# A mixture-of-experts tower on one core: both expert products in four 64x64 tiles of the array, with b2 added in the accumulator

**Profiler page.** The page is one execution under the profiler, slowest core; times in us unless marked ns, Lnnn a source line. Parts: engine busy times, 40 slices in busy tenths (PEclk is TensorE's granted clock), DMA queues, the critical chain, the costliest instruction groups (busy, mean ns, idle before and its releaser), DMA issues.

```text
span 211.6 us, 2796 instructions
## 1 busy us (share of the span) xinstructions
PE 180.6 (85%) x932; PEld 87.7 (41%) x932; DVE 114.6 (54%) x287; ACT 93.7 (44%) x222; POOL 36.5 (17%) x50
## 2 busy tenths in 40 slices
...
GB/s 157 38 110 162 104 70 134 139 6 2 3 3 80 239 251 17 3 0 9 158 251 177 36 0 3 83 213 251 47 39 3 77 253 247 43 8 0 0 0 36
DMA packets 18488, 18.26 MB, mean 86 GB/s; under 512 B 8738, under 2 KB 14796, under 8 KB 18473
## 3 DMA queue, kind: packets, MB, share of 16 engines
...
HBM read 17.12 MB, written 0.96 MB: 85 GB/s over the span
## 4 chain that ended last, share of the span: by engine, by line
PE 49%; SPq 13%; issue 12%; DVE 8%; DMA 8%; POOL 3%; ACT 3%; POOLq 1%; DVEq 0%
PE z L949 16%; PE y L958 14%; DMA gate_all<-gates_dram 4%; SPq L365 3%; DMA gate_last<-in_L_ffn_gate_w_dram 3%; PE z L852 3%; SPq L361 3%; PE a L893 3%; SPq L332 3%; PE a L884 2%; PE z L835 2%; PE a L899 2%; PE a L914 1%; DMA gates_dram<-gates_t 1%; ACT hid L465 1%
## 5 line engine op out<-in xcount | busy, mean ns | idle before, releaser
L465 ACT ACTIVATE hid<-z 128x375 f32<-128x375 f32 x128 | 54.6, 483 | 45.4 <-PE z L949 45.4
L949 PE MATMUL z<-xg,w_s 64*128 64x375 f32 x256 | 57.1, 527 | 0.0
L958 PE MATMUL y<-hid,w_s 128*64 128x375 f32 x256 | 54.4, 503 | 1.3 <-ACT hid L465 1.3
L783 DVE TENSOR_TENSOR xg<-xa_t,gate_all 128x375 f32<-128x375 f32 x64 | 34.3, 547 | 24.2 <-PE z L949 16.8
L949 PEld LDWEIGHTS z<-xg,w_s 64*128 64x128 f32 x256 | 20.1, 187 | 33.1 <-ACT hid L465 28.0
L958 PEld LDWEIGHTS y<-hid,w_s 128*64 128x64 f32 x256 | 12.8, 135 | 28.4 <-ACT hid L465 21.9
L524 POOL TENSOR_TENSOR stat_F<-stat_F,minus_half 125x6 f32<-125x6 f32 x4 | 5.8, 1446 | 71.5 <-DVE stat_F L586 71.5
L852 PE MATMUL z<-buf_a,conv_w 125*125 125x128 f32 x60 | 11.5, 375 | 3.3 <-DVE conv_w L633 3.3
L706 DVE SCALAR_TENSOR_TENSOR attn<-a,causal_cap 125x125 f32<-125x125 f32 (+1 forms) x16 | 5.3, 351 | 14.2 <-PE a L884 13.4
L852 PEld LDWEIGHTS z<-buf_a,conv_w 125*125 125x125 f32 x60 | 11.0, 283 | 3.6 <-DVE conv_w L633 3.4
L524 POOL TENSOR_TENSOR stat_A<-stat_A,minus_half 125x6 f32<-125x6 f32 x4 | 5.8, 1441 | 38.5 <-DVE stat_A L586 38.4
...
## 6 DMA issues: line engine op xcount, KB each, us to landing
...
```

The lines of the kernel that those rows point to most:

```text
L465: act.activation(hid[:, n % HID, b], z[e % 2][b][:, 0:TO], ACT.Relu).then_inc(hid_ready.sem, 1)
L783: nc.vector.tensor_tensor(xg[:, n % XG], xa_t[g % 2][:], gate_all[:, e], ALU.mult).then_inc(xg_ready.sem, 1)
L949: mm(z[e % 2][b][:, 0:TO], w1_s[f, e, :], xg[f, n % XG], start=True, stop=True).then_inc(z_done.sem, 1)
L958: ins = mm(y[g % 2][b * D:(b + 1) * D, 0:TO], w2_s[:, e, :], hid[:, (E * g + e) % HID, b], start=e == 0, stop=e == E - 1)
```

**Starting point.**

| | us |
|---|---|
| median of 3 runs | 211.48 (211.18 to 211.57) |
| the profiled execution, its own time | 213.57 |
| its span, first to last instruction | 211.6 |
| PE busy | 180.6 (85%) |
| DVE busy | 114.6 (54%) |
| ACT busy | 93.7 (44%) |
| POOL busy | 36.5 (17%) |
| first `in` (in0.0) begins | 72.25 |
| last `out` (out3.15) begins | 200.53 |

**Computes.**

```
h = h + attn(layernorm(h))
h = h + ffn(layernorm(h))

# ffn, for its input x of (8, 375, 64); E = 16 experts, F = 128, top 2
gate_logits = x @ gate_w + gate_b
topk_vals, topk_idx = top_k(gate_logits, 2);  topk_w = softmax(topk_vals)
h = relu(einsum('bsh,ehf->bsef', x, w1) + b1)
expert_out = einsum('bsef,efh->bseh', h, w2) + b2
moe = sum over the two chosen of topk_w * expert_out
y = x + moe
return (y - mean(y)) / sqrt(var(y) + EPS) * gamma + beta
```

**Modification.**

- **`in`**: the 128 columns of w1 are split in two halves h. An expert's first product is four products of 64 rows by 64 columns: batch b picks the half of the rows, h the half of the columns. It writes the same two banks of `z` as before and signals once instead of twice.
- **relu**: the two banks of a pair are now one tensor `z_pair`, and one instruction of 128x750 takes both batches.
- **`out`**: the 128 rows of w2 are split into halves h. It is four products of 64 by 64: h picks the half of the rows, b the half of the columns. The two halves h are added up in two banks, `y0` and `y1`, in every group.
- **Stage F**: `y_t` has two halves; ACT copies `y0`, DVE copies `y1` (new step F.0 on DVE); F.1 turns both, six products instead of three, which add up in `a1` instead of `y`. Since both banks of `y` are in use for each group, `out` of the next group waits until both copies are made. A`g`.2, which writes `a1`, waits for the F.2 of group g-2; F.1 waits for the gates of the next group to have left `a1`.
- **b2**: steps S.3, S.4, A.13 and `y_base` go. SP reads the gates of the group once more from DRAM, as 16 rows for each batch into `gate_rows` (two transfers, ahead of the fourth piece of `gate_all`), and a new step `b` on PE, once a group, multiplies them by b2 and adds into `y0` and `y1`. `xn2` has three buffers now and is added in F.2. POOL clears `b2_s` and `gate_rows` at the start.
- **Order**: all five lists of `plan` except SP's are written anew.

Line numbers of the changed kernel differ: `in` is line 934, `out` 947, `b` 955, relu 468, the F.1 product 915.

```diff
-        z = [[bank("z00"), bank("z01")], [bank("z10"), bank("z11")]]
+        z_pair = [ctx.enter_context(nc.psum_tensor(f"z{i}", [P, PAIR, 512], F32)) for i in range(2)]
+        z = [[pair[:, b] for b in range(PAIR)] for pair in z_pair]
...
-                T0.0 T0.1 S0.8 T1.0 T0.2 S0.1 T0.3 S0.2 T0.4 T1.1 T2.0 S0.4 T0.5 T1.2 T2.1 T3.0 T2.2 T1.3 A0.0 A0.1
+                T0.0 T0.1 T1.0 S0.8 S0.1 T0.2 S0.2 T2.0 T0.3 T0.4 T1.1 T2.1 T1.2 T2.2 T0.5 T1.3 T3.0 T2.3 T1.4 T2.4
...
                     for k, (e0, e1) in enumerate(zip(CHUNKS, CHUNKS[1:] + [E])):
+                        if k == ROWS_AT:
...
+                            for b in range(PAIR):
+                                sp.dma_start(gate_rows[b * D:b * D + E, g % 2, :], gates_dram[g, b])\
+                                    .then_inc(gate_rows_in.sem, 16)
...
-                    act.copy(y_t[:], y[g % 2][:, 0:TO]).then_inc(yt_ready.sem, 1)
+                    act.copy(y_t[:, 0], y[0][:, 0:TO]).then_inc(yt_ready.sem, 1)
...
-                for b in range(PAIR):
-                    act.wait_ge(z_done.sem, z_done.after(g, PAIR * e + b + 1))
-                    act.activation(hid[:, n % HID, b], z[e % 2][b][:, 0:TO], ACT.Relu).then_inc(hid_ready.sem, 1)
+                act.wait_ge(z_done.sem, n + 1)
+                act.activation(hid[:, n % HID], z_pair[e % 2][:, :, 0:TO], ACT.Relu).then_inc(hid_ready.sem, 1)
...
+                if s == 0:
+                    dve.wait_ge(y_added.sem, y_added.after(g, E))
+                    nc.vector.tensor_copy(y_t[:, 1], y[1][:, 0:TO]).then_inc(yt_ready.sem, 1)
...
-                        pe.wait_ge(y_base_ready.sem, y_base_ready.after(g - 1, 1))
+                        pe.wait_ge(xat_ready.sem, xat_ready.after(g - 1, 1))
...
+                        if g >= 2:
+                            pe.wait_ge(ln_cent["F"].sem, ln_cent["F"].after(g - 2, 1))
...
-                elif s == 13:
-                    pe.wait_ge(gates_t_ready.sem, gates_t_ready.after(g, 1))
-                    mm(a0[0:TOK, 0:NJ * D], gates_t[:], b2_diag[:].rearrange("p j d -> p (j d)"),
-                       start=True, stop=True).then_inc(b2_done.sem, 1)
...
-                    pe.wait_ge(yt_ready.sem, yt_ready.after(g, 1))
+                    pe.wait_ge(gates_t_ready.sem, gates_t_ready.after(min(g + 1, NG - 1), 1))
+                    pe.wait_ge(yt_ready.sem, yt_ready.after(g, 2))
                     for r in range(NR):
-                        ins = mm(y[g % 2][0:TOK, r * P:(r + 1) * P], y_t[:, r * TOK:(r + 1) * TOK], centring[:],
-                                 start=True, stop=True)
+                        for h in range(2):
+                            ins = mm(a1[0:TOK, r * P:(r + 1) * P], y_t[:, h, r * TOK:(r + 1) * TOK], centring[:],
+                                     start=h == 0, stop=h == 1)
...
-                    mm(z[e % 2][b][:, 0:TO], w1_s[f, e, :], xg[f, n % XG], start=True, stop=True).then_inc(z_done.sem, 1)
+                    for h in range(2):
+                        q = slice(h * D, (h + 1) * D)
+                        ins = mm(z[e % 2][b][q, 0:TO], w1_s[f, e, q], xg[f, n % XG], start=True, stop=True)
+                ins.then_inc(z_done.sem, 1)
...
-                if g >= 2 and e == 0:
-                    pe.wait_ge(ln_cent["F"].sem, ln_cent["F"].after(g - 2, 1))
+                if g and e == 0:
+                    pe.wait_ge(yt_ready.sem, yt_ready.after(g - 1, 2))
+                for h in range(2):
+                    q = slice(h * D, (h + 1) * D)
+                    for b in range(PAIR):
+                        ins = mm(y[h][b * D:(b + 1) * D, 0:TO], w2_s[q, e, :], hid[q, (E * g + e) % HID, b],
+                                 start=e == 0, stop=e == E - 1)
+                ins.then_inc(y_added.sem, 1)
+
+            def bias_out(g, _):
+                pe.wait_ge(gate_rows_in.sem, gate_rows_in.after(g, PAIR))
                 for b in range(PAIR):
-                    ins = mm(y[g % 2][b * D:(b + 1) * D, 0:TO], w2_s[:, e, :], hid[:, (E * g + e) % HID, b],
-                             start=e == 0, stop=e == E - 1)
...
+                    f = slice(b * D, (b + 1) * D)
+                    ins = mm(y[b][f, 0:TO], b2_s[f, :], gate_rows[f, g % 2], start=False, stop=False)
+                ins.then_inc(b2_added.sem, 1)
```

More of the change, by code:

```diff
@@ L20 @@
 CHUNKS = [0, 1, 2, 4, 6, 8, 10, 12, 14]
+ROWS_AT = 3
 ROW = 768
@@ L97, in audio_tower @@
         w2_s = sb("w2_s", [F, E, D])
-        b2_s = sb("b2_s", [E, D])
-        rep6 = sb("rep6", [E, NJ, E])
-        own_tile = sb("own_tile", [NJ * E, NJ])
-        b2_mean = sb("b2_mean", [NJ * E, 1])
-        b2_cent = sb("b2_cent", [NJ * E, D])
-        b2_diag = sb("b2_diag", [NJ * E, NJ, D])
+        b2_s = sb("b2_s", [P, D])
+        gate_rows = sb("gate_rows", [P, 2, TO])
         gamma_b = sb("gamma_b", [TOK, 1, D])
@@ L125, in audio_tower @@
         h2 = [sb(f"h2_{i}", [TOK, NJ, D]) for i in range(3)]
-        xn2 = sb("xn2", [TOK, NJ, D])
+        xn2 = [sb(f"xn2_{i}", [TOK, NJ, D]) for i in range(3)]
         xa = sb("xa", [TOK, NJ, D])
@@ L134, in audio_tower @@
         gates_t = sb("gates_t", [NJ * E, TOK])
-        y_base = [sb(f"y_base{i}", [TOK, NJ, D]) for i in range(2)]
         gates_dram = nc.dram_tensor("gates_dram", [NG, PAIR, E, TO], F32)
@@ L178, in audio_tower @@
         blanked = sem("blanked")
+        b2_blank = sem("b2_blank")
         const_pool = sem("const_pool")
@@ new lines, in audio_tower @@
+                A0.0 A0.1 T3.1 A0.2 T1.5 A0.3 A0.4 T3.2 A0.5 T2.5 T3.3 A0.8 A0.9 A1.0 T3.4 A1.1 A0.12 A1.2 A1.3
+                T3.5 A1.4 in0.0 in0.1 A1.5 out0.0 in0.2 out0.1 in0.3 out0.2 in0.4 out0.3 b0.0 in0.5 out0.4 in0.6
+                A1.8 out0.5 in0.7 A1.9 A2.0 out0.6 in0.8 A2.1 out0.7 in0.9 out0.8 in0.10 out0.9 in0.11 out0.10
+                A1.12 in0.12 out0.11 in0.13 out0.12 in0.14 out0.13 in0.15 out0.14 out0.15 F0.1 in1.0 in1.1 A2.2
+                out1.0 in1.2 out1.1 A2.3 out1.2 in1.3 A2.4 out1.3 in1.4 A2.5 b1.0 in1.5 out1.4 in1.6 out1.5 in1.7
@@ new lines, in audio_tower @@
+                out1.6 in1.8 out1.7 in1.9 out1.8 A2.8 in1.10 out1.9 A2.9 A3.0 out1.10 in1.11 A3.1 in1.12 out1.11
+                in1.13 out1.12 in1.14 out1.13 in1.15 out1.14 A2.12 out1.15 F1.1 A3.2 A3.3 A3.4 in2.0 in2.1 A3.5
+                out2.0 in2.2 out2.1 in2.3 out2.2 in2.4 out2.3 in2.5 b2.0 in2.6 out2.4 A3.8 out2.5 in2.7 A3.9 out2.6
+                in2.8 out2.7 in2.9 out2.8 in2.10 out2.9 in2.11 out2.10 in2.12 out2.11 in2.13 A3.12 out2.12 in2.14
+                out2.13 in2.15 out2.14 out2.15 F2.1 in3.0 in3.1 out3.0 in3.2 out3.1 in3.3 out3.2 in3.4 out3.3 in3.5
@@ L296, in walk @@
             for step in plan[engine].split():
-                kind, (g, s) = step.rstrip("0123456789."), step.lstrip("STAFXgateinou").split(".")
+                kind, (g, s) = step.rstrip("0123456789."), step.lstrip("STAFXbgateinou").split(".")
                 stages[kind](int(g), int(s))
```

123 lines of the change are left out of this document (46 added, 77 removed).

**Estimate beforehand.** PE was taken as the bound in the expert groups (busy 125.56 of 129.15 us). Terms summed to -6.9: profiled 213.57 to 206.7, or 204.6 in the median, range 199 to 210 (whole range 198 to 213).

**Outcome.** Run time went down by 3.8%.

The changed kernel took 203.73 us in the median (202.54 to 206.17, 4 runs), the kernel before 211.44 beside it, so 7.7 us less. The ratio, which leaves out the slow run of 206.17, is 0.962, 95% interval 0.957 to 0.966. The forecast was 204.6 (198 to 213). The profiled execution took 203.51 us with a span of 201.27.

A forecast was written before the change was run, and what follows sets the result against it.

The forecast's parts named there:

- The rule weighed in the prediction: On PE, weights load under running products only if those use other rows; four-tile products would still wait for weights.
- The new waits, 16.1: All new PE waits from the first `in` to the last `out`, mostly at group changes, low clock included: +16.1 us.
- One of the signs of being wrong: Forecast wrong if PE's idle time between first `in` and last `out` is far from 13 us.
- copies: PE waits for the copies of y ahead of F.1 at three group changes: 0.65 each, +1.95 us.
- first seam: PE waits from group 0 to 1, for `xg`, F0.2 and a mask: +2.6 us, 1.7 of it at A2.2.
- clock: PE's clock falls after idle time at the last two group changes: 2.5 and 1.0, +3.5 us.
- the terms -22.4 and +3.0: 64 experts each save 0.35 us on PE (-22.4); 20 places keep a 0.15 change of shape (+3.0).
- First `in` and end: First `in` at 71.5 against 72.25, -0.7 us (bounds 69.5 and 73.5); longer F3.1 and copy at the end, +0.8.
- Two tiles at a time: Rival: only two of four tiles run together, a product takes 1.27, 285 us; chance 0.05.
- a gap that stays: Rival: weights wait for the running product anyway, steps stay at 0.79 and 0.83, 221 us; chance 0.09.
- The seams that give it all back: Rival: clock falls at all three group changes, first `in` at 73.5, products take 0.64; 212 us, chance 0.15.
- The shorter seams: Rival: no fall of the clock at group changes, first `in` at 69.5; 199 us or less, chance 0.06.

The follow-up runs named there:

- e1: Changed kernel with `in` back to two products of 64x128, `out` still in four 64x64 tiles; ratio 1.054 to the kernel before.
- e2: Kernel before with only `in` in four 64x64 tiles, `out` still two products of 128x64; ratio 0.988 to the kernel before.
- e7: Kernel before, tiles unchanged, with PE's order in group 3 as two `in`, then two `out`; ratio 0.984 to the kernel before.
- after2: The changed kernel run once more, unchanged; 204.18 us, ratio 0.971 to the kernel before.
- e5: Changed kernel with two masks earlier on DVE and unread products in PE's waits between groups 1 and 2; ratio 0.957 to the kernel before.
- e12: Changed kernel with F.1 output in y[0], engine and SP orders rearranged, eleven unread products ahead of the first `in`; 191.04 us beside 210.47 for the kernel before.

**Why the prediction was right, and where it wasn't.**

- **Products.** 0.63 and 1.26 as forecast; e1, e2 and e7 show that the reason is the one given. This carries the result. The rule weighed in the prediction (the Trainium skill, "TensorE: Matmul & The Clock Gate", part 3, the mechanism) would have kept 0.79 to 0.83: the row at 155.20 contradicts it, since the loads go into rows in which products run. The same section names a second case in which a load may lie under running products, the background weight buffer; the row fits that. The page "TensorEngine Tiling (Array Packing)" of the Trainium skill, key properties, says that changing the mode drains TensorE, and e7 agrees, with 0.35 for two changes.
- **The new waits, 16.1, were over-sized.** This is the term that failed. Measured are 8.5 of idle time and some 1.9 of low clock (A3.4 and two `in`, 0.9 each), 10.4 in all. One of the signs of being wrong came with it: idle time of 8.6 and not about 13. By part: copies 2.28 (forecast 1.95); first seam 0.63 behind the copies (2.6); second 3.58 (3.8); third 2.03 (3.05); A1.8 and A3.8 none (1.2); clock 1.9 at one seam (3.5 at two). The worst is A2.2 at the first seam, 0.29 instead of 1.7: I let in1.0 start with the first `xg`, but F0.1 (1.47) stood ahead of it, and the third `xg`, behind which F0.2 stands on DVE, came 2.3 after the first (98.38 and 100.70) and not 2.9 as in the earlier trace rows.
- **The rest of the work saved less than forecast.** PE's busy time in the stretch fell by 16.0 (125.56 to 109.59, with the 0.55 at the ends that the window cuts off), where my terms give 19.5 and the low clock takes 1.9 of it back: 1.6 are missing. I added up PE's time by line, from the start of each record to the start of the next and without idle time. The expert products had 102.9 before; with `b` they have 88.4 after, 0.9 of it low clock. That is 15.4 less, where 22.4 - 3.0 - 2.5 forecast 16.9. So most of what is missing, 1.5, lies in the terms -22.4 and +3.0: an expert took 1.61 on average before and not 1.62 (0.8 for 64), and for the other 0.7 the changes to other shapes would have cost more than the 0.15 a place that I took. Of the rest, A.13 is as forecast (2.5), F.1 costs 2.0 (2.2), and A.2 to A.4 fell by 1.7 where A1.3 and A1.4 were to give 2.3.
- **First `in` and end.** 71.91 instead of 72.25 (forecast -0.7): one execution can't show that, since after2 has 68.64 and e5, with the same list ahead of it, 67.87, both below my bound of 69.5. Behind the start of the last `out` there are 0.95 more (11.61 against 10.66), forecast 0.8.
- **The sum.** It forecast -6.9 between the profiled executions, and there it was -10.1 (213.57 to 203.51). The difference is mainly the waits, 5.7 less than forecast, against the 1.6 that the work saved less. In the medians it is -7.7, and that is near my number partly by chance: the profiled execution of before lay 2.1 above its median, that of after at its own.
- **The rivals.** Two tiles at a time and a gap that stays were ruled out by the pace of 1.26. The seams that give it all back were half true: they cost 10 us, and e12, whose stretch is 6.9 us shorter with 2.3 of idle time left, shows that some two thirds of that could be had. The shorter seams came, but by shorter waits: the clock did fall, and so that rival's reason was wrong.
